# One attention kernel with experts: the softmax weights are normalised by ScalarE, not by VectorE

## The chip, the core and the metric

One core of a Trainium2 chip runs the whole program in one launch. The metric is the device time in microseconds (us), the median of several executions; lower is better.

## What is computed

Sixteen batches of 256 rows of 256 numbers, f32. The reference, cut to what matters:

```python
    # attention over 120 context rows, in a window around p_t
    score = jnp.einsum('nqh,hk,nlk->nql', decoder_h_t, W_a, encoder_outputs)   # decoder_h_t = layernorm(x)
    score = jnp.where(mask[:, None, :], -1000000000.0, score)
    align = jax.nn.softmax(score, axis=2)
    gauss = jnp.exp(-(idx[None, :] - p_t[:, None]) ** 2 / DEV_POW)
    align = align * gauss[:, None, :]
    context = jnp.einsum('nql,nlh->nqh', align, encoder_outputs)
    cat = jnp.concatenate([context, decoder_h_t], axis=2)
    return jnp.tanh(cat @ W_c.T)
    ...
    # then 8 experts, the best 2 for each row
    x = x + _L0_xcond_ref(ctx_1024, _layernorm(x, axis=-1), _lenS2, condB_pt, L0_xcond_W_a, L0_xcond_W_c)
    x = x + _L0_ffn_ref(_layernorm(x, axis=-1), L0_ffn_w12, L0_ffn_w3, L0_ffn_gate_w)
```

## The kernel before, in words

The program has two stages. The first goes over the batches in steps, `step(s)` for s = -1 to 15, and is written out for each engine by hand: every engine has its own instruction list, in the order of its own `step`, and semaphores (`s_...`) tie the lists together. A batch is 2 row tiles of 128 rows (QT = 2). In step s three batches are in work: n = s + 1 (its rows are turned and its keys made), a = s (its attention) and o = s - 1 (its new rows, `x + tanh(...)`, are finished, turned and given to the router). The second stage runs over slots of rows sorted by expert (from about 130 us to the end); its first parts are put into steps 14 and 15.

What happens to the attention weights of batch a, in the order of the data:
- TensorE makes the scores `psSE` (L1524); VectorE adds the mask and takes the minimum (`tS`, `tmin`, L1155).
- ScalarE makes `ex`, the exponentials, and their sums (L661), one instruction for each row tile.
- VectorE multiplies the sums by the rows' scale (`rs`, L1200) and takes the reciprocal `rinv` (L1207).
- `en` = `ex` times `rinv` (L1218), on VectorE, one instruction of 128x240 for both tiles.
- TensorE turns `en` (L1571), ScalarE copies the result as `eT` (L690), and TensorE multiplies it with the values `vg` (L1581). This product closes the step on TensorE; the next thing in its list is the next batch's scores.

TensorE's list in a step is: scores of a, keys of n (L1536), rows of n turned (L1591), in even steps from 4 on the numbering of the routed rows (L1622 to L1628), L1557 (the part of the output that needs no attention), new rows of o turned (`psX2T`, L1599), values of n (L1563), `en` turned (L1571), router of o (L1609, needs `h2T`), L1581 (needs `eT`).

ScalarE's list in a step is: tanh of o (L652), `ex` (L661), `kn` (L669), `hT` (L702), `h2T` (L679, the copy of the turned new rows), in some steps `high` (L643, a copy of 128x1024 of an expert's weights), `eT` (L690), `vg` (L693). The table SPLIT_AT says which steps have a `high`: 1, 2, 4, 6, 8, 10, 12 and 13. VectorE's `low` (L870), which takes the rest of the same weights, waits for it. In step 15 a table load for Silu and a stage copy stand between `h2T` and `eT`, in step 14 a stage copy.

VectorE's list has, before `rinv`, the sums for the scores, from step 4 on in even steps the routed rows' numbers (L987, waits for TensorE's `psP`), the sum of the new rows (`add_residual`, L1060), statistics of the rows to come (L1178, L1179), in odd steps from 3 on the first part of the routing, and in steps 0 to 2 at the end the masks (L858 to L865). After `en` come the statistics of the new rows (L1064 to L1076), whose `ve` GpSimd raises to a power (L584), then the rest of the routing and `low`.

Of the kernel before, what the change touches and what calls it, by code (L numbers as in the profile page):

```python
# [21 lines left out]
ACT = mybir.ActivationFunctionType  # L22
ALU = mybir.AluOpType
# [3 lines left out]
P = 128  # L27
NB = 16
QT = 2
D = 256  # L30
DC = D // P
L = 120
# [52 lines left out]
def here(n):  # L85

    return 0 <= n < NB


def after(n):  # L90

    return n + 1


def room(n, ring):

    return max(0, n + 1 - ring)


def group_ending(b):  # L100

    return next((i for i, g in enumerate(GROUPS) if g[-1] == b), None)
# [17 lines left out]
def powers(s):  # L120

    return s + 2
# [8 lines left out]
def build(nc, x_d, ctx_d, cond_d, len_d, wa_d, wc_d, w_d, gate_d, out_d):  # L131
# [4 lines left out]
    with ExitStack() as ctx:  # L136
        def sem(name):
            return ctx.enter_context(nc.semaphore(name))
# [30 lines left out]
        with ExitStack() as one:  # L169
# [25 lines left out]
            ex = sb("ex", [P, QT, L])  # L195
            en = sb("en", [P, QT, L])
# [39 lines left out]
            rinv = sb("rinv", [P, QT])  # L236
# [113 lines left out]
        s_ri = sem("s_ri")  # L350
        s_en = sem("s_en")
        s_eTp = sem("s_eTp")
# [283 lines left out]
        def _(act):  # L636
# [4 lines left out]
            def high(e):  # L641
                act.wait_ge(s_w3[e], 16)
                act.activation(w3[:, e, 0, :], w3[:, e, 1, :].bitcast(F32), ACT.Copy).then_inc(s_whi, 1)  # L643

            def step(s):
                o, a, n = s - 1, s, s + 1
                if here(o):
                    act.wait_ge(s_o, after(o))
                    act.wait_ge(s_rstd, powers(o - 1))
                    act.wait_ge(s_x2, room(o, 1))  # L650
                    for j in range(QT):
                        t = act.activation(th[:, j, :], psO[:, j, 0:D], ACT.Tanh,  # L652
                                           scale=rstd[:, (o - 1) % RR, j:j + 1])
                    t.then_inc(s_th, 1)
                if s == NB - 1:
                    round_x(0)
                if here(a):
                    act.wait_ge(s_t, after(a))
                    act.wait_ge(s_en, room(a, 1))
                    for j in range(QT):  # L660
                        e = act.activation(ex[:, j, :], tS[:, j, :], ACT.Exp, bias=tmin[:, j:j + 1], scale=-1.0,  # L661
                                           accum_out=rsum[:, j:j + 1])
                    e.then_inc(s_ex, 1)
                if here(n):
                    if n == 0:
                        keep_rows(n)
                    act.wait_ge(s_k, after(n))
                    act.wait_ge(s_s, room(n, 1))
                    act.activation(kn[:, :, :], psK, ACT.Copy, scale=-1.0).then_inc(s_kn, 1)  # L669
                    if n >= 1:  # L670
                        keep_rows(n)
                if s == -1:
                    act.wait_ge(s_gdev, 2)
                    act.activation(gauss[:, :], gdev[:, :], ACT.Exp, scale=-1.0 / DEV_POW).then_inc(s_gauss, 1)
                    act.wait_ge(s_gauss, 1)
                if here(o):
                    act.wait_ge(s_x2T, after(o))
                    act.wait_ge(s_g, room(o, 1))
                    act.activation(h2T[:, :, :, :], psX2T[:, :, :, :], ACT.Copy).then_inc(s_h2T, 1)  # L679
                if s == NB - 1:  # L680
                    act.activation(unused[:, :], ident[:, 0:1], ACT.Silu)
                    stage_high(0, 1)
                if s in SPLIT_AT:
                    high(SPLIT_AT[s])
                if s == NB - 2:
                    stage_high(0, 0)
                if here(a):
                    act.wait_ge(s_eTp, after(a))
                    act.wait_ge(s_o, room(a, 1))
                    act.activation(eT[:, :, :], psSE[0:L, 2:4, :], ACT.Copy).then_inc(s_eT, 1)  # L690
                if here(n):
                    act.wait_ge(s_v, after(n))
                    act.activation(vg[:, n % 2, :], psV[0:L, :], ACT.Copy, scale=gauss[:, n:n + 1]).then_inc(s_vg, 1)  # L693
                if s == NB - 1:
                    silu(0, 0)
                if group_ending(s - 2) is not None:
                    gates(group_ending(s - 2))

            def keep_rows(n):
                act.wait_ge(s_xT, after(n))  # L700
                act.wait_ge(s_o, room(n, 2))
                act.activation(hT[:, n % 2, :, :, :], psXT[:, :, :, :], ACT.Copy).then_inc(s_hT, 1)  # L702

            def gates(g):
                act.wait_ge(s_dm, after(g))
                act.activation(half[:, :], dm[:, :], ACT.Tanh, scale=0.5).then_inc(s_half, 1)
# [14 lines left out]
            def stage_high(j, h):  # L721
                if j == 0 and h == 0:
                    act.wait_ge(s_w12, 16 * NE)
                    act.wait_ge(s_etab, 3)
                if j == 0 and h == 1:
                    act.wait_ge(s_v, after(NB - 1))
                if j == EARLY and h == 0:
                    act.wait_ge(s_tab, 1)
                e = act.value_load(entry(j, 1), min_val=0, max_val=NE - 1)
                if j >= PAIRS + 1:  # L730
                    act.wait_ge(s_h, 2 * (j - 2) + 1 + h)
                elif 1 <= j < PAIRS:
                    act.wait_ge(s_h, 2 * (j - 1) + 1 + h)
                act.activation(staged(j, h)[:, 0, :, :],  # L734
                               w12[:, ds(e, 1), :, h * PAIR:(h + 1) * PAIR].rearrange("p a b c -> p (a b) c"),
                               ACT.Copy).then_inc(s_sthi, 1)

            def round_x(i):
                act.wait_ge(s_xtp, after(i))
                if i >= 2:  # L740
                    act.wait_ge(s_h, 2 * (i - 1))
                n = PAIR if paired(i) else P
                act.activation(xt2[:, i % 2, 0, :, 0:n], psX0 if i == 0 else psX[:, :, 0:n], ACT.Copy).then_inc(s_xhi, 1)  # L743

            def silu(j, h):
                act.wait_ge(s_h, 2 * j + 1 + h)
                if j >= 1:
                    act.wait_ge(s_hlo, 2 * (j - 1) + 1 + h)
                act.activation(sil[:, h, :, :], psH[h][:, :, 0, :], ACT.Silu).then_inc(s_sil, 1)  # L749
# [38 lines left out]
            for s in range(-1, NB):  # L788
                step(s)
# [48 lines left out]
        def _(dve):  # L838
# [304 lines left out]
            def step(s):  # L1143
                o, a, n, m = s - 1, s, s + 1, s - 2
# [5 lines left out]
                if here(a):  # L1150
# [3 lines left out]
                    for j in range(QT):  # L1154
                        t = dve.tensor_tensor_reduce(out=tS[:, j, :], in0=psSE[:, j, 0:L], in1=bias[:, a, :],  # L1155
                                                     scale=rstd[:, (a - 1) % RR, j:j + 1], scalar=BIG,
# [51 lines left out]
                if here(n):  # L1208
# [3 lines left out]
                    one = dve.tensor_scalar(ve[:, 0:2], mv[:, :, 1:2].rearrange("p a b -> p (a b)"), EPS, None, ALU.add)  # L1212
                    if not here(o):
                        one.then_inc(s_ve, 1)
                if here(a):
                    dve.wait_ge(s_ri, after(a))
                    dve.wait_ge(s_eTp, room(a, 1))
                    dve.tensor_tensor(en[:, :, :], ex[:, :, :], rinv[:, :].unsqueeze(2).to_broadcast([P, QT, L]),  # L1218
                                      ALU.mult).then_inc(s_en, 1)
                if here(o):  # L1220
                    new_statistics(o)
                if route:
# [51 lines left out]
            for s in range(-1, NB):  # L1274
                step(s)
# [549 lines left out]
```

## Time and profile before

| | before |
|---|---|
| median of 3 runs | 468.21 us (467.98 to 468.94) |
| the profiled execution | 468.26 us, span of its instructions 466.4 us |
| TensorE busy, matmuls | 450.3 us (97%) |
| VectorE busy | 345.9 us (74%) |
| ScalarE busy | 280.6 us (60%) |
| GpSimd busy | 213.5 us (46%) |
| chain that ended last | PE 88%, DVE 7%, DMA 1%, ACT 1% |

PE is TensorE's matmuls and PEld its weight loads, DVE is VectorE, ACT is ScalarE, POOL is GpSimd. A weight load may start while the matmul ahead of it still runs, so the start of the first load of a group tells when TensorE went on to that group. A row's duration goes to the end of its last write; the next instruction of the same engine may start before that. The share of busy time is a mean over two stages with different needs; the first ends near 130 us.

### The profile page before, as it was taken

The page shows a single profiled execution, that of the slowest core. Times are in us where ns is not written, and L with a number is a line of the kernel's source. Part 1 is how long each engine was busy: PE and PEld are TensorE (multiplying, and loading weights), DVE is VectorE, ACT ScalarE, POOL GpSimd, SP SyncE. Part 2 cuts the span into 40 slices and gives each one's busy share as a digit, 9 for nine tenths or more (in the row PEclk, how much of TensorE's full clock was granted, in tenths as well). Part 3 has the DMA queues.
Part 4 walks back from the last instruction along what each step waited for, and adds up shares of the span by engine and source line. Part 5 has one row for each costly group of instructions (what it writes and reads, how often), then busy time and mean ns, then how long its engine had stood idle before and what let it go on. Part 6 is the DMA issues. An engine that isn't in the chain of part 4 may idle for free.

```text
span 466.4 us, 11091 instructions
## 1 busy us (share of the span) xinstructions
PE 450.3 (97%) x3500; PEld 432.4 (93%) x3500; DVE 345.9 (74%) x922; ACT 280.6 (60%) x529; POOL 213.5 (46%) x184
## 2 busy tenths in 40 slices
PE   5999999999999998999999999999999999999994
PEld 5898999999899998999999999999999999998883
DVE  5898787778888888676777677677767767766871
ACT  2556556556676656665666666566666656666771
POOL 3122676678657486524333422432342244255842
PEclk9999999999999999999999999999999999999998
DMA  7786778986343485523523442353244234223413
GB/s 237 251 278 168 277 251 290 311 292 202 107 138 103 69 246 130 103 48 50 91 39 58 74 68 48 51 88 51 48 72 71 48 51 80 36 37 61 56 22 36
DMA packets 39688, 55.21 MB, mean 118 GB/s; under 512 B 4432, under 2 KB 35280, under 8 KB 38608
## 3 DMA queue, kind: packets, MB, share of 16 engines
q1 hardware_dynamic: 25776, 35.49, 24.6%
q0 software_dynamic: 13296, 18.23, 23.1%
q8 instruction: 30, 0.49, 0.5%
q10 hardware_dynamic: 560, 0.79, 0.5%
q14 instruction: 26, 0.21, 0.2%
HBM read 29.44 MB, written 25.05 MB: 117 GB/s over the span
## 4 chain that ended last, share of the span: by engine, by line
PE 88%; DVE 7%; DMA 1%; ACT 1%; issue 1%; POOLq 0%; SPq 0%; ACTq 0%; DVEq 0%
PE psY L1687 19%; PE psHa L1664 19%; PE psHb L1664 19%; PE psO L1557 5%; PE psO L1581 3%; PE psX L1647 3%; PE psSE L1524 2%; PE psR L1609 2%; PE psKV L1536 2%; PE psKV L1563 2%; PE psHb L1701 2%; PE psHa L1701 2%; PE psY L1750 2%; DMA leni<-length 1%; PE psX2T L1599 1%
## 5 line engine op out<-in xcount | busy, mean ns | idle before, releaser
L598 POOL DMA_INDIRECT out_rows<-yb,meta x71 | 115.6, 1628 | 174.8 <-ACT yb L762 135.7
L1110 DVE TENSOR_TENSOR stage<-w,stage 128x1024 fp32r<-128x1024 f32 x70 | 85.7, 1225 | 31.7 <-ACT stage L734 31.3
L1664 PE MATMUL psHb<-xt,stage 128*128 128x256 f32 x768 | 99.7, 286 | 0.4 <-ACT th L713 0.4
L1664 PE MATMUL psHa<-xt,stage 128*128 128x256 f32 x768 | 97.7, 283 | 1.0 <-DVE xt L1100 1.0
L1687 PE MATMUL psY<-w,ht 128*128 x768 | 97.8, 283 | 0.7 <-DVE ht L1120 0.4
L1664 PEld LDWEIGHTS psHa<-xt,stage 128*128 128x128 f32 x768 | 94.4, 192 | 1.2 <-DVE xt L1100 1.2
L1687 PEld LDWEIGHTS psY<-w,ht 128*128 128x128 f32 x768 | 94.5, 192 | 1.1 <-issue 1.1
L1664 PEld LDWEIGHTS psHb<-xt,stage 128*128 128x128 f32 x768 | 93.9, 191 | 0.5 <-issue 0.5
L571 POOL DMA_INDIRECT expert_rows<-x,idx x64 | 65.1, 1017 | 37.1 <-DVE idx L996 21.4
L734 ACT ACTIVATE stage<-w 128x1024 fp32r x70 | 74.0, 1059 | 6.9 <-issue 2.9
L1116 DVE TENSOR_TENSOR sil<-sil,psHb 128x512 f32<-128x512 f32 x32 | 22.0, 687 | 43.1 <-ACT sil L749 43.1
L749 ACT ACTIVATE sil<-psHb 128x512 f32<-128x512 f32 x32 | 19.1, 597 | 55.3 <-PE psHb L1664 55.3
L762 ACT ACTIVATE yb<-psY,meta 128x256 f32<-128x256 f32 x71 | 30.3, 472 | 30.6 <-PE psY L1687 22.7
L1120 DVE TENSOR_TENSOR ht<-sil,ht 128x512 fp32r<-128x512 f32 x64 | 43.8, 685 | 0.7 <-ACT ht L755 0.7
L755 ACT ACTIVATE ht<-sil 128x512 fp32r<-128x512 f32 x64 | 39.5, 617 | 4.9 <-DVE sil L1116 4.9
L584 POOL TENSOR_TENSOR rstd<-ve,mhalf 128x4 f32<-128x4 f32 (+1 forms) x18 | 20.6, 1143 | 35.8 <-DVE ve L1076 25.3
L1557 PE MATMUL psO<-wc,hT 128*128 128x256 f32 x128 | 30.9, 384 | 0.3 <-DVE wc L1267 0.2
L749 ACT ACTIVATE sil<-psHa 128x512 f32<-128x512 f32 x32 | 19.1, 597 | 19.1 <-PE psHa L1664 19.1
L1557 PEld LDWEIGHTS psO<-wc,hT 128*128 128x128 f32 x128 | 23.0, 190 | 3.2 <-DVE wc L1267 0.4
L1100 DVE TENSOR_TENSOR xt<-psX,xt 128x512 fp32r<-128x512 f32 (+1 forms) x38 | 24.3, 639 | 1.1 <-ACT xt L743 0.6
L1088 DVE TENSOR_SCALAR xb<-xb 128x256 f32<-128x256 f32 x66 | 24.2, 408 | 0.0
L1116 DVE TENSOR_TENSOR sil<-sil,psHa 128x512 f32<-128x512 f32 x32 | 21.8, 680 | 1.1 <-ACT sil L749 1.1
(204 smaller groups left out, 634.6 us busy)
## 6 DMA issues: line engine op xcount, KB each, us to landing
xb<-expert_rows SPq DMA_DIRECT2D x32, 272.0 KB, 3.5
w<-w_experts SPq DMA_DIRECT2D x8, 1024.0 KB, 7.6
w<-w_experts SPq DMA_DIRECT2D x8, 512.0 KB, 5.4
out_rows<-x SPq DMA_DIRECT2D x16, 256.0 KB, 3.1
x<-x_in SPq DMA_DIRECT2D x15, 256.0 KB, 4.2
expert_rows<-tail SPq DMA_DIRECT2D x9, 272.0 KB, 3.4
cx<-context SPq DMA_DIRECT2D x16, 120.0 KB, 4.0
out_rows<-yb,meta POOLq DMA_INDIRECT x71, 4.2
```

The costliest lines, as they stand in the source:

```text
L571: pool.indirect_dma_start(xs, bass.IndirectOffsetOnAxis(ap=idx[:, g % IR, k, tile:tile + 1], axis=0), xt[:, b % XR, j, :], None).then_inc( ...
L598: pool.indirect_dma_start(out_d, bass.IndirectOffsetOnAxis(ap=meta[:, k % MR, h, NE:NE + 1].bitcast(I32), axis=0), yb[:, k % 2, h, :], Non ...
L734: act.activation(staged(j, h)[:, 0, :, :], w12[:, ds(e, 1), :, h * PAIR:(h + 1) * PAIR].rearrange("p a b c -> p (a b) c"), ACT.Copy).then_ ...
L749: act.activation(sil[:, h, :, :], psH[h][:, :, 0, :], ACT.Silu).then_inc(s_sil, 1)
L755: act.activation(ht[:, 0, 2 * h:2 * h + 2, :], sil[:, h, :, :], ACT.Copy).then_inc(s_hhi, 1)
L762: act.activation(yb[:, k % 2, h, :], psY[:, h, :], ACT.Copy, scale=meta[:, k % MR, h, ds(e, 1)]).then_inc(s_yb, 1 if paired(k) else 2)
L1110: dve.tensor_tensor(staged(j, h)[:, 1, :, :], w12[:, ds(e, 1), :, h * PAIR:(h + 1) * PAIR].rearrange("p a b c -> p (a b) c"), staged(j, h) ...
L1116: dve.tensor_tensor(sil[:, h, :, :], sil[:, h, :, :], psH[h][:, :, 1, :], ALU.mult).then_inc(s_hid, 1)
L1120: dve.tensor_tensor(ht[:, 1, 2 * h:2 * h + 2, :], sil[:, h, :, :], ht[:, 0, 2 * h:2 * h + 2, :].bitcast(F32), ALU.subtract).then_inc(s_hlo, 1)
L1557: pe.matmul(psO[:, j, 0:D], hT[:, a % 2, j, c, :], wc[:, DC + c, :], start=c == 0, stop=False)
L1664: mm = pe.matmul(psH[h][:, m, side, :], stage[h][:, wpart, 2 * c + side, m * P:(m + 1) * P], xt2[:, j % 2, xpart, c, :], start=n == 0, sto ...
L1687: mm = pe.matmul(psY[:, h, :], ht[:, hpart, c, h * P:(h + 1) * P], w3_flat[:, ds(w + (wpart * W3 + c * D), D)], start=c == 0 and h == 0 an ...
```

## The change

The one VectorE instruction that makes `en` goes. In its place ScalarE makes `en`, one scaled copy for each row tile, in its list between `hT` and `h2T`; it waits there for `rinv` and for the turning of the batch before. Two of the program's semaphores change hands with it: `s_en` is now raised by ScalarE, and `s_ri` is awaited there.

```diff
@@ scalar, step(s), ahead of the copy of the new rows
+                if here(a):
+                    act.wait_ge(s_ri, after(a))
+                    act.wait_ge(s_eTp, room(a, 1))
+                    for j in range(QT):
+                        e = act.activation(en[:, j, :], ex[:, j, :], ACT.Copy, scale=rinv[:, j:j + 1])
+                    e.then_inc(s_en, 1)
                 if here(o):
                     act.wait_ge(s_x2T, after(o))
                     act.wait_ge(s_g, room(o, 1))
@@ vector, step(s)
-                if here(a):
-                    dve.wait_ge(s_ri, after(a))
-                    dve.wait_ge(s_eTp, room(a, 1))
-                    dve.tensor_tensor(en[:, :, :], ex[:, :, :], rinv[:, :].unsqueeze(2).to_broadcast([P, QT, L]),
-                                      ALU.mult).then_inc(s_en, 1)
                 if here(o):
                     new_statistics(o)
```

ScalarE's list in a step with a `high` (step 4; `w<-w` is `high`), before:

```order
L661 ACTIVATE ex,rsum<-tS,tmin 128x120 x2
L669 ACTIVATE kn<-psKV 128x240
L702 ACTIVATE hT<-psXT 128x512
L679 ACTIVATE h2T<-psX2T 128x512
L643 ACTIVATE w<-w 128x1024
L690 ACTIVATE eT<-psSE 120x256
L693 ACTIVATE vg<-psKV,gauss 120x256
```

and with the change (lines behind it have moved by six):

```order
L661 ACTIVATE ex,rsum<-tS,tmin 128x120 x2
L669 ACTIVATE kn<-psKV 128x240
L708 ACTIVATE hT<-psXT 128x512
L680 ACTIVATE en<-ex,rinv 128x120 x2
L685 ACTIVATE h2T<-psX2T 128x512
L643 ACTIVATE w<-w 128x1024
L696 ACTIVATE eT<-psSE 120x256
```

The two `en` stand ahead of `h2T`, `high` and `eT`; nothing else has changed places.

VectorE's list around `rinv` in an even step, before:

```order
L1200 TENSOR_TENSOR rs<-rsum,rstd 128x2
L1207 RECIPROCAL rinv<-rs 128x2
L1212 TENSOR_SCALAR ve<-mv 128x2
L1218 TENSOR_TENSOR en<-ex,rinv 128x240
L1064 BN_STATS bst<-x 128x6
L1065 BN_STATS bst<-x 128x6
```

and with the change:

```order
L1206 TENSOR_TENSOR rs<-rsum,rstd 128x2
L1213 RECIPROCAL rinv<-rs 128x2
L1218 TENSOR_SCALAR ve<-mv 128x2
L1070 BN_STATS bst<-x 128x6
L1071 BN_STATS bst<-x 128x6
```

The statistics of the new rows follow `ve` at once.

## Rows read from the trace of the kernel before

**Rows 1.** Busy us by stretch: PE, PEld, DVE, ACT, POOL, PEclk, DMA share, GB/s.

```profile
37.00:130.00 93.00, 92.09 (x659) 84.14 (x658) 74.87 (x405) 55.05 (x150) 61.48 (x60) 1.00 0.73 240
```

**Rows 2.** The waits: who waited for whom, us in total, times, longest.

```profile
DVE tS L1155 <- PE psSE L1524: 11.1, 12, 1.2
...
PEld psSE L1571 <- DVE en L1218: 2.0, 4, 0.7
...
PE psSE L1571 <- DVE en L1218: 0.6, 2, 0.3
```

**Rows 3.** Groups by line: out<-in, shapes, xcount | busy us, mean ns | idle.

```profile
L652 ACT ACTIVATE th<-psO,rstd 128x256 f32<-128x256 f32 x30 | 12.6, 471 | 13.0 <-PE psO L1581 13.0
L661 ACT ACTIVATE ex<-tS,tmin 128x120 f32<-128x120 f32 x32 | 12.4, 387 | 15.2 <-DVE tmin L1155 15.2
L669 ACT ACTIVATE kn<-psKV 128x240 f32<-128x240 f32 x16 | 5.6, 349 | 1.3 <-PE psKV L1536 1.3
L1218 DVE TENSOR_TENSOR en<-ex,rinv 128x240 f32<-128x240 f32 x16 | 6.6, 412 | 0.0
```

**Rows 4.** Timeline, step 12: start us, us, engine, line, operation [idle before, releaser].

```profile
104.41 0.14 DVE L1207 RECIPROCAL rinv<-rs 128x2 f32<-128x2 f32 x1
104.50 0.60 ACT L679 ACTIVATE h2T<-psX2T 128x512 f32<-128x512 f32 x1 [1.47 <-PE psX2T L1599]
104.59 0.41 DVE L1218 TENSOR_TENSOR en<-ex,rinv 128x240 f32<-128x240 f32 x1
104.99 1.05 ACT L643 ACTIVATE w<-w 128x1024 fp32r<-128x1024 f32 x1
105.27 0.97 PEld L1609 LDWEIGHTS psR<-gw,h2T 128*128 128x128 f32 x8
105.94 0.38 ACT L690 ACTIVATE eT<-psSE 120x256 f32<-120x256 f32 x1
106.37 0.73 PEld L1581 LDWEIGHTS psO<-vg,eT 120*128 120x128 f32 x4
```

**Rows 5.** Timeline, step 11.

```profile
96.27 0.16 DVE L1207 RECIPROCAL rinv<-rs 128x2 f32<-128x2 f32 x1
...
97.04 0.60 ACT L679 ACTIVATE h2T<-psX2T 128x512 f32<-128x512 f32 x1 [1.13 <-PE psX2T L1599]
```

**Rows 6.** Timeline, steps 2, 6 and 10: the reciprocal and the copy of the new rows.

```profile
29.50 0.17 DVE L1207 RECIPROCAL rinv<-rs 128x2 f32<-128x2 f32 x1
29.56 0.60 ACT L679 ACTIVATE h2T<-psX2T 128x512 f32<-128x512 f32 x1
...
59.56 0.17 DVE L1207 RECIPROCAL rinv<-rs 128x2 f32<-128x2 f32 x1
59.84 0.60 ACT L679 ACTIVATE h2T<-psX2T 128x512 f32<-128x512 f32 x1 [1.48 <-PE psX2T L1599]
...
89.62 0.60 ACT L679 ACTIVATE h2T<-psX2T 128x512 f32<-128x512 f32 x1 [1.50 <-PE psX2T L1599]
89.69 0.17 DVE L1207 RECIPROCAL rinv<-rs 128x2 f32<-128x2 f32 x1
```

**Rows 7.** Timeline, step 3.

```profile
37.01 0.59 ACT L679 ACTIVATE h2T<-psX2T 128x512 f32<-128x512 f32 x1
...
37.46 0.16 DVE L1207 RECIPROCAL rinv<-rs 128x2 f32<-128x2 f32 x1
...
38.28 0.97 PEld L1609 LDWEIGHTS psR<-gw,h2T 128*128 128x128 f32 x8
```

**Rows 8.** Timeline, step 15.

```profile
126.70 0.16 DVE L1207 RECIPROCAL rinv<-rs 128x2 f32<-128x2 f32 x1
126.75 0.60 ACT L679 ACTIVATE h2T<-psX2T 128x512 f32<-128x512 f32 x1 [1.02 <-PE psX2T L1599]
...
129.85 0.39 ACT L690 ACTIVATE eT<-psSE 120x256 f32<-120x256 f32 x1
...
130.43 0.73 PEld L1581 LDWEIGHTS psO<-vg,eT 120*128 120x128 f32 x4
```

## The prediction, made before the changed kernel was run

> **What bounds the kernel now.** I read the stretches first. From 37 to 130 us, steps 3 to 15 of the stage that the change touches, TensorE is busy 92.09 of 93.00 us at a granted clock of 1.00, the upper of its two levels, 2.4 GHz [rows 1]. So it is TensorE that sets the end, and anything that makes it wait in a step is lost for good: the step's last product (L1581) comes later, the next scores come later with it, and the other engines follow them. Then the waits: TensorE waited for `en` six times in the whole kernel, four of them with its weight loads (2.0 us together) and two with the products (0.6) [rows 2]. The two kinds may overlap; 2.0 to 2.6 us is all that an earlier `en` could ever give, and the question is whether a step has slack for a later one.
>
> Then I followed one step in the timeline, step 12, which has a `high` (a ScalarE copy of expert weights) in it [rows 4]. ScalarE copies the new rows (`h2T`) from 104.50, starts `high` at 104.99, the transposed weights `eT` at 105.94, and ends that at 106.32. TensorE loads `eT` at 106.37, 0.05 us later. TensorE's router products had ended their loads at 105.27 + 0.97 = 106.24. So at this place it is already ScalarE's queue that releases TensorE: **h2T, high, eT is a chain without slack.** The reader should see that each of the three starts 0.10 us before the one ahead of it ends (104.50 + 0.60 against 104.99; 104.99 + 1.05 against 105.94): they run back to back, and the engine's idle time, large as it is over the whole kernel, lies elsewhere in the step.
>
> **The change, part by part.**
>
> *Removed:* one VectorE multiplication per batch, 16 in all, 412 ns each [rows 3], some 0.33 us of its queue with the overlap of its neighbours. I cost this at nothing. What follows on VectorE are the statistics of the new rows, whose result goes to GpSimd and is wanted a step later, and then `low`, which waits for ScalarE's `high`, an instruction that now comes later. What VectorE does next for TensorE are the next scores' sums (L1155), and those wait for TensorE in 12 of 16 steps, 11.1 us in all [rows 2]. If that cover were gone, the 16 x 0.33 = 5.3 us would be the most that could come back.
>
> *Added:* two ScalarE copies of 128x120 per batch, scaled by a per-partition number, 32 in all. The trace has no such copy. The nearest row is `ex`, 128x120 from SBUF to SBUF with a per-partition bias: 387 ns [rows 3]. With the overlap of 0.10 us the queue moves on by 0.287 us for one, **0.57 us for two**, and the second ends 0.29 + 0.39 = 0.68 us after the first began. The bounds: from above `th`, 256 elements with a scale, 471 ns, so 0.37 for one and 0.74 for two. From below `kn`, 240 elements without one, 349 ns; taking off 120 elements at the slope between it and the 512 of `h2T` (597 ns; 0.91 ns an element) leaves 0.24 us, so 0.14 for one and 0.28 for two. I take `ex`, which has the same shape and memories.
>
> *The wait that is added:* ScalarE now stands still for `rinv` (release 0.05 us after its end, as for `eT` above), and behind it on its queue are `h2T`, `high`, `eT`. So `h2T` can't start before **end of rinv + 0.05 + 0.57**. The cost of a step is by how much that is later than its start now, where the chain behind it has no slack.
>
> The steps with a `high` are 1, 2, 4, 6, 8, 10, 12, 13:
> - Step 12 [rows 4]: rinv ends 104.55, so h2T starts 105.17 in place of 104.50: 0.67 us.
> - Step 2 [rows 6]: rinv ends 29.67, h2T 30.29 in place of 29.56: 0.73.
> - Step 6 [rows 6]: rinv ends 59.73, h2T 60.35 in place of 59.84: 0.51. Steps 4 and 8 show the same pattern: 3 x 0.51 = 1.53.
> - Step 10 [rows 6]: rinv ends 89.86, h2T 90.48 in place of 89.62: 0.86.
> - Steps 1 and 13 are as step 11 [rows 5]: in odd steps TensorE doesn't number rows between the scores and L1557, VectorE doesn't wait for those numbers (L987), and rinv is early. In step 11 it ends 96.43, and h2T could start 97.05 against 97.04 now. Nothing. The same holds for steps 5, 7, 9.
>
> Together 0.67 + 0.73 + 1.53 + 0.86 = 3.79 us.
>
> Two steps without `high` are late too, since VectorE reaches `rinv` late in them (masks are made ahead of it in one, rows of experts normalised in the other). Step 3 [rows 7]: rinv ends 37.62, h2T starts 38.24 in place of 37.01 and ends 38.84, and the router can load at 38.89 in place of 38.28: 0.61. Step 14 shows the same pattern: 2 x 0.61 = 1.22.
>
> Step 15 [rows 8]: rinv ends 126.86, h2T starts 127.48 in place of 126.75, 0.73 later; behind it are the Silu table, a stage copy and eT, which ends at 130.24 while TensorE loads it at 130.43, a slack of 0.19. At most 0.54; I take 0.45, because the copies ahead of eT may hide a little more.
>
> `en` itself: in step 12 it would end at 105.28, in place of 105.00; the transposes start that much later, but the products behind them wait for h2T or eT anyway, so this is inside the numbers above and not added.
>
> **Sum:** 3.79 + 1.22 + 0.45 = 5.46 us. Against the profiled execution, 468.26 us, that is **473.7 us**, 1.2% more. The profiled execution is 0.05 above the median of the runs shown, which changes nothing. The phase of the experts starts that much later and is otherwise as before: no queue of DMAs is passed, no transfer is moved, and it hangs on TensorE and on counts of the same events.
>
> The price enters nine steps: with the lower bound it is 9 x 0.29 = 2.6 less (471.1), with the upper 9 x 0.17 = 1.5 more (475.2), and the odd steps, with no slack left for h2T, may add a few tenths.
>
> **What the skill says for and against.** The traces show that the same numbers take 0.41 us on VectorE and by the estimate 0.68 on ScalarE. The Trainium skill, "ScalarE: Activation LUTs", section "Rules for kernel authors", says to multiply on VectorE and not on ScalarE; it argues by the time per element, in bf16, and here the type is f32. By that rule, taken as a rule on the one operation, the sum would be the second rival's, 469.9. The other way, "Perfetto Trace Analysis", section "Optimizing Scalar/DVE Operations" of the Trainium skill, says that work may be moved from VectorE to ScalarE where VectorE is saturated; that would make the third rival true, 466.3, and by the rows the sum is the forecast's.
>
> **The rivals.**
>
> 1. *The chain has slack that I don't see:* in the eight `high` steps eT may be awaited only by coincidence with the end of the router products (106.24 against 106.32 in step 12). Against it: a router that starts 0.4 us later doesn't give that back. If all of it were hidden: 468.3, no change.
>
> 2. *Only the later `en` counts,* not what stands behind it. It comes 0.68 - 0.41 = 0.27 us later, and costs where TensorE waited for it, six times [rows 2]: 1.6 us, 469.9. It holds if h2T isn't held up, that is if rinv came 0.62 us ahead of h2T's start. That is so in the odd steps [rows 5] and not in the others [rows 4, 6].
>
> 3. *VectorE is what TensorE waits for (the faster side).* VectorE is busy 74.87 of 93.00 us [rows 1]. If its queue, shorter by 0.33 us a batch, brings `rinv` and the scores' sums forward, the waits for `en` shrink. The place would be steps 2 and 3, where VectorE makes the masks, and step 14; the price is at most the 2.0 us of [rows 2], so 466.3. It decides from the point where VectorE is not idle before L1155 and `low` doesn't wait for `high`. Against it: removed work behind `rinv` in a step can help only the next one, and in between stands `low`, which ScalarE now releases later.
>
> 4. *ScalarE becomes the limit of every step:* if a copy costs what `th` does and the wait for rinv more than 0.05, the odd steps lose too, 6 x 0.2 = 1.2 over the upper bound, and more where tanh of the next step is pushed back: some 477.
>
> **How the numbers follow.** A measurement of this kernel tells 0.2% (0.9 us) from no change. My forecast, with its bounds 471.1 to 475.2: 0.84. Rival 1 (same): 0.03. Rival 2 (slower, 469.9): 0.05. Rival 3 (faster): 0.03. Rival 4 (slower, 477): 0.05. So faster 0.03, same 0.03, slower 0.94. The range goes from the lower bound, 471.1, to 476.0, between the upper bound and rival 4, for the tenths of the odd steps.
>
> **What the profile after will show.** Right: `en` on ScalarE x32 at about 0.38 us, waits of ScalarE for VectorE's rinv; h2T 0.5 to 0.9 us later within the even steps from 2 and in step 3; TensorE's weights for L1581 waiting for eT in the `high` steps and its router for h2T in 3 and 14; TensorE busy as long as now and idle some 5 us more, all before 135 us; the stage of the experts as long as now. Wrong: a wait of the router or of L1581 that doesn't grow, or idle time of TensorE in the stage of the experts, or h2T that starts where it did because rinv comes earlier.

## The result, and the profile after

The changed kernel takes 473.91 us (median of 5 runs, 473.73 to 474.24) against 468.21 before: a ratio of 1.012, 95% interval 1.0108 to 1.0132. The forecast was 473.7 us.

The page of the changed kernel, its head (busy us, share of the span, instructions) and TensorE's clock in 40 slices:

```profile
span 472.0 us, 11107 instructions
PE 453.6 (96%) x3500; PEld 433.0 (92%) x3500; DVE 340.7 (72%) x906; ACT 290.9 (62%) x561; POOL 214.0 (45%) x184
...
PEclk9999999999999999999999999999999999999998
```

The span is 5.6 us longer, VectorE has 5.2 us less to do and ScalarE 10.3 more. The clock is as before. Where the time lies is seen by stretches (columns as in [rows 1]):

```profile
37.00:135.00 98.00, 95.10 (x664) 84.70 (x663) 71.67 (x395) 62.93 (x178) 64.13 (x60) 1.00 0.70 227
135.00:472.00 337.00, 327.04 (x2652) 320.30 (x2650) 242.60 (x424) 210.22 (x337) 143.11 (x95) 0.99 0.39 71
```

The last 337.0 us answer to the last 336.4 of before. Nearly the same weight loads (84.70 us against the 84.14 of [rows 1]) now need 98 us in place of 93: the time came in the first stage. The loads are the better measure here than the matmuls, whose rows run on into a wait: for the same wait for `en` in step 14 the weight loads show 0.99 us and the matmuls 0.58. The waits of TensorE's weight loads up to 137 us, and two of VectorE's and ScalarE's in the whole kernel, those that answer to [rows 2]:

```profile
PEld psSE L1572 <- ACT en L680: 4.3, 9, 1.0
PEld psR L1610 <- issue: 2.8, 8, 0.4
PEld psO L1582 <- ACT eT L696: 2.3, 8, 0.7
...
ACT en L680 <- DVE rinv L1213: 14.6, 15, 2.2
...
DVE tS L1161 <- PE psSE L1525: 14.0, 12, 1.7
...
DVE w L876 <- ACT w L643: 7.4, 8, 1.3
```

Nine waits for `en` in place of four, eight of the router, eight for `eT`. The profile names no one for the router's waits; its loads start 0.12 us after the end of `h2T` in the even steps from 2 to 14 and 0.07 after it in step 3, so I put them down to `h2T`. ScalarE now stands 14.6 us waiting for `rinv`. VectorE has gained nothing for anyone: it waits longer for the scores (14.0 us against 11.1) and now for `high` in all eight steps (7.4 us), where it did so in two before (1.3).

The price of the two copies, the row that answers to [rows 3], and step 12, which answers to [rows 4]:

```profile
L680 ACT ACTIVATE en<-ex,rinv 128x120 f32<-128x120 f32 x32 | 10.9, 387 | 14.6 <-DVE rinv L1213 14.6
```

```profile
108.25 0.14 DVE L1213 RECIPROCAL rinv<-rs 128x2 f32<-128x2 f32 x1
108.42 0.68 ACT L680 ACTIVATE en<-ex,rinv 128x120 f32<-128x120 f32 x2 [1.56 <-DVE rinv L1213]
109.01 0.57 ACT L685 ACTIVATE h2T<-psX2T 128x512 f32<-128x512 f32 x1
109.15 0.19 PEld L1572 LDWEIGHTS psSE<-ident,en 128*120 128x120 f32 x2 [0.40 <-ACT en L680]
109.49 1.04 ACT L643 ACTIVATE w<-w 128x1024 fp32r<-128x1024 f32 x1
109.70 0.97 PEld L1610 LDWEIGHTS psR<-gw,h2T 128*128 128x128 f32 x8 [0.35 <-issue]
110.43 0.37 ACT L696 ACTIVATE eT<-psSE 120x256 f32<-120x256 f32 x1
110.85 0.73 PEld L1582 LDWEIGHTS psO<-vg,eT 120*128 120x128 f32 x4 [0.19 <-ACT eT L696]
```

The reader should follow ScalarE down the rows: it is released 0.03 us after `rinv` ends (108.39), makes the pair (0.59 us to the next start), then `h2T`, `high`, `eT`, each 0.1 us into the end of the one ahead. TensorE stops three times on the way, 0.40 for `en`, 0.35 for `h2T`, 0.19 for `eT`, and only the last counts for the step. Step 11, the odd step of [rows 5]:

```profile
100.18 0.68 ACT L680 ACTIVATE en<-ex,rinv 128x120 f32<-128x120 f32 x2 [0.55 <-DVE rinv L1213]
100.88 0.60 ACT L685 ACTIVATE h2T<-psX2T 128x512 f32<-128x512 f32 x1
101.33 0.36 PEld L1572 LDWEIGHTS psSE<-ident,en 128*120 128x120 f32 x2
101.65 0.97 PEld L1610 LDWEIGHTS psR<-gw,h2T 128*128 128x128 f32 x8
```

Here `en` could have let `h2T` start at 100.77 and it started at 100.88, by its own data (the turning of the new rows, `psX2T`, ended at 100.84): nothing is lost.

Taking in each step the start of the first weight load of the closing product (L1582, L1581 before), after less before, and of that the growth from step to step, gives the cost of each step. The change's column ends with 136.15 against the 130.43 of [rows 8], 5.72 us, to which step 0 (16.87 against 16.59) gives 0.28.

| step | forecast | the change | wait_only | work_only | even_on_act | odd_on_act | en_behind_h2T | high_late_after | high_late_before |
|---|---|---|---|---|---|---|---|---|---|
| 2 | 0.73 | 0.69 | 0.13 | 0.39 | 0.70 | 0.00 | 0.56 | 0.69 | 0.00 |
| 3 | 0.61 | 0.59 | 0.02 | -0.01 | -0.01 | 0.60 | 0.26 | 0.60 | 0.00 |
| 4 | 0.51 | 0.48 | 0.05 | 0.00 | 0.48 | 0.00 | 0.56 | 0.21 | -0.20 |
| 6 | 0.51 | 0.48 | 0.05 | 0.00 | 0.48 | 0.00 | 0.57 | 0.21 | -0.20 |
| 8 | 0.51 | 0.49 | 0.06 | 0.01 | 0.49 | 0.01 | 0.57 | 0.22 | -0.19 |
| 10 | 0.86 | 0.83 | 0.26 | -0.01 | 0.83 | 0.01 | 0.56 | 0.55 | -0.02 |
| 12 | 0.67 | 0.65 | 0.09 | 0.00 | 0.66 | 0.00 | 0.56 | 0.37 | -0.20 |
| 14 | 0.61 | 0.75 | 0.43 | 0.00 | 0.65 | 0.01 | 0.43 | 0.75 | 0.01 |
| 15 | 0.45 | 0.49 | -0.01 | 0.01 | 0.00 | 0.41 | 0.27 | 0.50 | 0.00 |
| 1, 5, 7, 9, 11, 13, each | 0 | 0.00 | 0.05 or less | 0.00 | 0.00 | 0.00 | 0.56 to 0.60 | 0.01 | 0.00 |

Step 0 is not in the table. Its shift went from -0.10 to +0.44 in kernels whose first step does just what it did before (work_only, odd_on_act), so the 0.28 of the change can't be put down to it.

### The profile page after: what moved, and what is told of

Same layout as the page of the kernel before. It is cut to its first block, busy times and chain, and to the rows that moved or that the text cites. A ratio compares the mean times of both kernels' runs of the same rounds, so it can differ in the third digit from the quotient of the medians.

```text
span 472.0 us, 11107 instructions
## 1 busy us (share of the span) xinstructions
PE 453.6 (96%) x3500; PEld 433.0 (92%) x3500; DVE 340.7 (72%) x906; ACT 290.9 (62%) x561; POOL 214.0 (45%) x184
## 4 chain that ended last, share of the span: by engine, by line
PE 83%; DVE 8%; ACT 4%; issue 3%; DMA 1%; POOLq 0%; ACTq 0%; DVEq 0%
PE psY L1688 19%; PE psHb L1665 19%; PE psHa L1665 18%; PE psO L1582 3%; PE psX L1648 3%; PE psKV L1537 3%; PE psSE L1525 3%; PE psO L1558 3%; PE psHb L1702 2%; PE psHa L1702 2%; PE psY L1751 2%; PE psR L1610 1%; PE psXT L1592 1%; PE psKV L1564 1%; DVE x L1066 1%
## 5 line engine op out<-in xcount | busy, mean ns | idle before, releaser
L571 POOL DMA_INDIRECT expert_rows<-x,idx x64 | 68.2, 1066 | 42.6 <-DVE idx L1002 26.9
L584 POOL TENSOR_TENSOR rstd<-ve,mhalf 128x4 f32<-128x4 f32 (+1 forms) x18 | 18.0, 1000 | 36.0 <-DVE ve L1082 25.3
```

The source lines that it names most:

```text
L571: pool.indirect_dma_start(xs, bass.IndirectOffsetOnAxis(ap=idx[:, g % IR, k, tile:tile + 1], axis=0), xt[:, b % XR, j, :], None).then_inc( ...
```

## The experiments

Nine kernels, in the order in which they ran. The time is the median; ratios are to the kernel before on the same chip.

**The wait alone (wait_only).**

In the kernel before, ScalarE's step, ahead of `h2T`:

```diff
+                if here(a):
+                    act.wait_ge(s_ri, after(a))
                 if here(o):
                     act.wait_ge(s_x2T, after(o))
```

> The kernel before, en still on VectorE, with ScalarE's wait for rinv put ahead of its copy of the new rows (h2T), and no copies. My theory (wait and work add up ahead of h2T, and a step costs what h2T is late): h2T moves only where rinv plus release is later than its start before. From the rows of before: step 2 +0.16 us, step 10 +0.29, step 12 +0.10, steps 3 and 14 under 0.05 each at the router, others nothing. Sum 0.6 us: 468.8, against 473.9 of the change. Rival, that a standing ScalarE is the cost by itself: most of the 5.7 us is here, 472 or more. Rival, that only the later en costs: en is not later, 468.2.

Ratio 1.0017 (1.0000 to 1.0034), 469.65 against 468.39 us; by the profiled executions the span is 0.9 longer. By the table 1.2 us, twice what I expected and a fifth of the change's cost: steps 2, 10 and 12 paid 0.13, 0.26 and 0.09. What I had not expected is step 14, 0.43. There TensorE was released by `eT`, and ahead of `eT` stands the stage copy, which starts 0.95 us after `h2T` (the router alone was 0.08 late):

```profile
121.22 0.60 ACT L681 ACTIVATE h2T<-psX2T 128x512 f32<-128x512 f32 x1 [2.15 <-DVE rinv L1209]
122.17 1.06 ACT L736 ACTIVATE stage<-w 128x1024 fp32r x1 [0.36 <-issue]
123.14 0.37 ACT L692 ACTIVATE eT<-psSE 120x256 f32<-120x256 f32 x1
...
123.56 0.73 PEld L1583 LDWEIGHTS psO<-vg,eT 120*128 120x128 f32 x4 [0.31 <-ACT eT L692]
```

**The work alone (work_only).**

In the kernel before, in the same place, with `spare` a new tile that nobody reads:

```diff
+            spare = sb("spare", [P, QT, L])
...
+                if here(a):
+                    for j in range(QT):
+                        act.activation(spare[:, j, :], ident[:, 0:L], ACT.Copy, scale=ident[:, j:j + 1])
                 if here(o):
                     act.wait_ge(s_x2T, after(o))
```

> The kernel before, with two more ScalarE copies of 128x120 per batch in the place of the change (a constant is copied, with a per-partition scale, to a spare tile), which wait for nothing. My theory: in the steps from 4 on ScalarE stands idle for 0.7 to 1.5 us before h2T, and the 0.58 us of the two copies fit in. Only step 2, where h2T follows hT without idle time, is late, by some 0.5. Sum 0.5 us: 468.7. Rival, that ScalarE's additional work is the cost: 16 x 0.58 = 9 us at most, and in the steps with high 8 x 0.58 = 4.6, so 472.8.

Ratio 0.9997 (0.9983 to 1.0012), 468.35 us. Step 2 paid 0.39, all others nothing. Step 12 shows where the copies went:

```profile
103.19 0.67 ACT L679 ACTIVATE spare<-ident 128x120 f32<-128x120 f32 x2
104.77 0.60 ACT L683 ACTIVATE h2T<-psX2T 128x512 f32<-128x512 f32 x1 [0.91 <-PE psX2T L1603]
```

The idle time ahead of `h2T` shrank from 1.47 us [rows 4] to 0.91. So neither the wait nor the work makes the 5.7 us. By the table they cost 1.2 and 0.4 us by themselves; together they cost it all, since the work can start only when the wait is over, and the idle time lies ahead of that. No run has both of them with `en` left on VectorE, so what the later `en` costs by itself is not measured alone; in step 12 of the change it is covered, since behind the wait for `en` the router waits another 0.35 us for `h2T`.

**By parity (even_on_act, odd_on_act).**

ScalarE makes `en` in the even steps and VectorE in the odd ones (in odd_on_act the 0 and the 1 are exchanged):

```diff
-                if here(a):
+                if here(a) and a % 2 == 0:
                     act.wait_ge(s_ri, after(a))
...
-                if here(a):
+                if here(a) and a % 2 == 1:
                     dve.wait_ge(s_ri, after(a))
```

> en on ScalarE in the even steps only, on VectorE in the odd ones. My theory: the even steps carry their measured shifts, 0.28 + 0.69 + 0.48 + 0.48 + 0.49 + 0.83 + 0.65 + 0.75 = 4.65 us: 472.9. If the price were one for each moved multiplication, half of 5.7: 471.1.

> The complement: en on ScalarE in the odd steps only. My theory: steps 3 and 15 alone pay, 0.59 + 0.49 = 1.08 us: 469.3. Price by number: 471.1. If VectorE's shorter queue brought something anywhere, it would be seen here: under 468.2.

472.59 us (1.0079, 1.0055 to 1.0103) and 469.15 us (1.0010, 0.9998 to 1.0023). The second time alone can't be told from no change; its step table can, by 0.60 and 0.41 us in steps 3 and 15. The steps carry their own price: the two columns of the table put together give the change's, to 0.1 us in each step. Eight multiplications taken off VectorE in the odd steps brought nothing in return, neither there nor in the step behind.

**en behind h2T (en_behind_h2T).** ScalarE's `en`, with its waits, stands after `h2T` and ahead of `high`.

```diff
+                if here(o):
+                    act.wait_ge(s_x2T, after(o))
+                    act.wait_ge(s_g, room(o, 1))
+                    act.activation(h2T[:, :, :, :], psX2T[:, :, :, :], ACT.Copy).then_inc(s_h2T, 1)
                 if here(a):
                     act.wait_ge(s_ri, after(a))
...
                     e.then_inc(s_en, 1)
-                if here(o):
-                    act.wait_ge(s_x2T, after(o))
-                    act.wait_ge(s_g, room(o, 1))
-                    act.activation(h2T[:, :, :, :], psX2T[:, :, :, :], ACT.Copy).then_inc(s_h2T, 1)
```

> The change with ScalarE's en behind h2T in place of ahead of it (still ahead of high and eT). My theory: h2T isn't held by rinv any more, but en is, by h2T, and eT follows. Steps with high and even: high still starts 0.58 us later, so about 0.57 as now; odd steps 1, 5, 7, 9, 11, 13: en can start only when h2T leaves ScalarE, 0.5 us after h2T's start, and ends 0.7 us later than the turning of en wants it, some 0.6 each; steps 3 and 14 some 0.25. Sum 8 us: 476.5. Rival, that the cost is h2T held by the wait for rinv: with that gone 468.2 to 469.8.

476.59 us, 1.0172 (1.0158 to 1.0187). The place that the change chose is the better one. The odd steps from 1 to 13, but for step 3, now pay 0.56 to 0.60 each. Step 11:

```profile
102.92 0.60 ACT L679 ACTIVATE h2T<-psX2T 128x512 f32<-128x512 f32 x1 [1.25 <-PE psX2T L1600]
103.41 0.67 ACT L684 ACTIVATE en<-ex,rinv 128x120 f32<-128x120 f32 x2
...
104.12 0.19 PEld L1572 LDWEIGHTS psSE<-ident,en 128*120 128x120 f32 x2 [0.79 <-ACT en L684]
```

`rinv` had ended at 102.19; `en` stood behind `h2T` until 103.41, and TensorE waited 0.79 us for it.

**high behind eT (high_late_after, high_late_before).** In steps 4, 6, 8, 10 and 12, in the changed kernel and in the one before.

```diff
+LATE = (4, 6, 8, 10, 12)
...
-                if s in SPLIT_AT:
+                if s in SPLIT_AT and s not in LATE:
                     high(SPLIT_AT[s])
...
                     act.activation(vg[:, n % 2, :], psV[0:L, :], ACT.Copy, scale=gauss[:, n:n + 1]).then_inc(s_vg, 1)
+                if s in LATE:
+                    high(SPLIT_AT[s])
```

> The change, with high moved behind eT and vg on ScalarE in steps 4, 6, 8, 10, 12. My theory: high is what passes the 0.5 to 0.8 us of a late h2T on to eT. Without it the router products end the wait: in step 12 0.30 us later than before the change in place of 0.65, in step 6 0.15 in place of 0.48. Some 0.35 less in each of five steps, 1.7 us: 472.2. Rival, that eT isn't on the path (the router is): 473.9.

> The kernel before, with high moved behind eT and vg in the same five steps. My theory: in these steps TensorE waits for eT 0.13 us past the end of the router's loads, where it goes on 0.08 before that end in the others; so 0.2 us less in each of five steps: 467.2. Rival (my rival 1 turned round: eT comes just in time by coincidence and releases nothing): 468.2. A third way: VectorE's low, released 0.9 us later, pushes the next scores' sums: slower than 468.2.

The changed kernel: 472.53 us, 1.0087 (1.0072 to 1.0101) of the kernel before, 1.4 us less than the change, by the times and by the table. Five steps cost 0.21, 0.21, 0.22, 0.55 and 0.37 in place of 0.48, 0.48, 0.49, 0.83 and 0.65: 0.27 to 0.28 less in each, where I had expected 0.35. So `high` hands the late `h2T` on to `eT`, and the router, which waits for `h2T` itself, is the next to end.

The kernel before: 467.63 against 468.42 us on that chip, 0.9984 (0.9975 to 0.9992), which is faster than both kernels of this case by a little. Four steps gained 0.20 us each. Step 12:

```profile
104.09 0.60 ACT L681 ACTIVATE h2T<-psX2T 128x512 f32<-128x512 f32 x1 [1.48 <-PE psX2T L1603]
105.17 0.39 ACT L692 ACTIVATE eT<-psSE 120x256 f32<-120x256 f32 x1 [0.48 <-PE psSE L1575]
105.46 0.47 ACT L695 ACTIVATE vg<-psKV,gauss 120x256 f32<-120x256 f32 x1
105.81 1.06 ACT L645 ACTIVATE w<-w 128x1024 fp32r<-128x1024 f32 x1
...
104.87 0.97 PEld L1613 LDWEIGHTS psR<-gw,h2T 128*128 128x128 f32 x8
105.76 0.73 PEld L1585 LDWEIGHTS psO<-vg,eT 120*128 120x128 f32 x4
```

The closing product now loads 0.08 us before the router's loads end (105.84), where in [rows 4] it loaded 0.13 after that. Step 10 gained only 0.02: in the kernel before, its closing product had loaded at 91.49, already 0.06 before the end of the router's loads (90.58 + 0.97 = 91.55), so there `eT` held it back by 0.02 us at most:

```profile
90.58 0.97 PEld L1609 LDWEIGHTS psR<-gw,h2T 128*128 128x128 f32 x8
91.06 0.38 ACT L690 ACTIVATE eT<-psSE 120x256 f32<-120x256 f32 x1
```

VectorE's `low` started 1.2 us later within these steps, not 0.9, and `rinv` ended 0.32 to 0.40 us later in the odd steps behind them (5, 7, 9, 11 and 13). No step lost anything by it. So the third way of the expectation sets in, but stays inside the slack of a kernel in which `h2T` doesn't wait for `rinv`.

**Two more copies, ahead of the wait and behind it (spare_ahead, spare_behind).**

In the changed kernel, spare_ahead:

```diff
+                if here(a):
+                    for j in range(QT):
+                        act.activation(spare[:, j, :], ident[:, 0:L], ACT.Copy, scale=ident[:, j:j + 1])
                 if here(a):
                     act.wait_ge(s_ri, after(a))
```

In spare_behind the same three lines stand after `e.then_inc(s_en, 1)`, ahead of `h2T`.

> The change with two more ScalarE copies per batch (a constant to a spare tile), put ahead of the wait for rinv. My theory: ScalarE stands idle there until rinv comes (0.5 us in odd steps, 1.5 in even ones), and only step 2, where rinv finds hT just done, is late by some 0.3: 474.2. Rival, that the amount of ScalarE's work counts: as the run below.

> The change with the same two copies put behind en, still ahead of h2T. My theory: the price of the second pair is the whole 0.58 in steps 2, 3, 4, 6, 8, 10, 12, 14, 15 (9 x 0.58 = 5.2), and the odd steps now pay too, since their slack of 0.1 at h2T and 0.1 to 0.2 at the router is used up: steps 5, 7, 9, 11 some 0.35 each, 1 and 13 some 0.3 each, together 2.0. Sum 7.2 over the change: 481.1. If the price went with the number of copies it would be 5.7 more, 479.6; if slack were left, less than that.

Ahead of the wait: 474.52 us, 1.0129 (1.0110 to 1.0148), 0.6 more than the change, which the interval doesn't separate from it. By the steps it is 0.5: step 2 grew from 0.69 to 0.95 and step 0 from 0.28 to 0.67, and steps 14 and 15 were 0.15 shorter together. Behind it: 485.09 us (484.75 to 488.40), 1.0379 (1.0338 to 1.0419), 11.2 more by the medians. So the same two copies cost next to nothing in one place and more than the change itself in the other.

I had expected 7.2 of those 11.2. Step by step, steps 2, 3, 4, 6, 8, 10 and 12 grew by 0.56 to 0.58 over the change, as expected, steps 7 and 13 by 0.33 and 0.48, steps 1, 14 and 15 by 0.18, 0.47 and 0.49; but steps 5, 9 and 11 by 1.62, 1.63 and 1.84, where 0.35 was expected. The stretches from closing product to closing product, steps 4 to 11, with the PEclk column before the last two:

```profile
43.30:50.95 7.65, 6.85 (x54) 5.98 (x52) 4.17 (x21) 5.44 (x16) 3.40 (x4) 1.00 0.53 151
50.95:59.80 8.85, 8.85 (x50) 8.25 (x51) 6.37 (x37) 5.43 (x16) 6.28 (x6) 0.81 0.74 250
59.80:68.50 8.70, 7.90 (x59) 6.93 (x58) 4.61 (x23) 5.70 (x18) 4.86 (x6) 1.00 0.58 173
...
84.75:93.60 8.85, 8.85 (x50) 8.31 (x51) 6.37 (x37) 5.34 (x16) 5.52 (x6) 0.81 0.84 267
...
102.70:111.70 9.00, 9.00 (x50) 8.09 (x50) 6.49 (x39) 5.21 (x17) 4.63 (x6) 0.81 0.85 299
```

In steps 5, 9 and 11 the granted clock is 0.81 on the mean, where it is 1.00 in the others shown. The 0.81 is a mean of the two levels: in step 5 it was 0.51 while the scores and keys ran, the lower level (1.2 GHz), and 1.00 before and after.

```profile
51.70:55.20 3.50, 3.50 (x17) 3.41 (x16) 1.50 (x8) 1.41 (x5) 2.89 (x3) 0.51 0.55 221
...
51.70 1.96 PEld L1529 LDWEIGHTS psSE<-kn,hT 128*128 128x128 f32 x8
53.55 1.76 PEld L1541 LDWEIGHTS psKV<-cx,wa 128*128 128x128 f32 x8
55.22 0.47 PEld L1596 LDWEIGHTS psXT<-ident,x 128*128 128x128 f32 x4
```

The eight weight loads of the scores took 1.96 us, where they take 1.08 in the kernel before and in the change, and those of the keys 1.76 in place of 0.97: 1.67 us more. Of that 1.3 to 1.5 us show in each of the three steps beyond the expectation, 4 us in all: 7.2 + 4 = 11.2. By the steps the growth is 11.0 and 0.2 in step 0, so the sum closes to some 0.2 us, the steps that paid less than expected against those that paid more.

## Why the prediction was right, point by point

- **The chain h2T, high, eT has no slack:** shown. In the even steps from 2 to 12 a step cost what `h2T` was late in it, to 0.03 us (step 12: 0.68 and 0.65). In step 3, which has no `high`, it cost what the router was late, 0.59, while `h2T` was 1.22 late. Moving `high` off the chain took back 0.27 to 0.28 us in each of five steps of the change, and 0.20 in four of the kernel before. Rival 1, that eT came just in time by coincidence, is refuted by that gain of 0.20 us in four steps. In step 10 it was true, to 0.02 us.
- **The price of the pair:** the copy took 387 ns, as `ex` did. (The Trainium skill, "ScalarE: Activation LUTs", section "What ACT_TABLE_LOAD costs", gives 186 ns and 0.833 ns an element, 93 ns more for a scale from memory and 93 ns of overlap: by it an estimate of 379 ns and 0.29 us to the next start, and the trace agrees with 387 ns and 0.59 us for two.) In the sum, the pair took 0.59 us of the queue in place of 0.57, the release 0.03 in place of 0.05. The two small errors cancelled: 0.62 us was forecast from the end of `rinv` to `h2T`, and 0.62 is in step 12.
- **The steps:** nine were named. The sum over them was 5.46; measured 5.45. Each is within 0.04, but for step 14. That the sums agree to 0.01 is luck: seven steps came out 0.02 to 0.04 shorter, 0.19 together, and steps 14 and 15 were 0.18 longer.
- **Step 14 was mis-sized:** 0.61 forecast, 0.75 measured. The router's part was nearly right: its loads started 0.65 us later within the step. The other 0.10 came by `eT`, which I had not reckoned with: "Step 14 shows the same pattern" left out the stage copy that stands ahead of `eT` there. Before, then with the change:

```profile
120.48 1.06 ACT L734 ACTIVATE stage<-w 128x1024 fp32r x1 [0.32 <-issue]
120.88 0.97 PEld L1609 LDWEIGHTS psR<-gw,h2T 128*128 128x128 f32 x8
121.45 0.37 ACT L690 ACTIVATE eT<-psSE 120x256 f32<-120x256 f32 x1
122.16 0.73 PEld L1581 LDWEIGHTS psO<-vg,eT 120*128 120x128 f32 x4
```

```profile
125.32 0.57 ACT L685 ACTIVATE h2T<-psX2T 128x512 f32<-128x512 f32 x1
126.01 1.06 ACT L740 ACTIVATE stage<-w 128x1024 fp32r x1
126.97 0.37 ACT L696 ACTIVATE eT<-psSE 120x256 f32<-120x256 f32 x1
127.39 0.73 PEld L1582 LDWEIGHTS psO<-vg,eT 120*128 120x128 f32 x4
```

Before, `eT` ended at 121.82 and the closing product loaded at 122.16, so there were some 0.3 us of slack; `h2T` was 1.27 late. After, `eT` ended at 127.34 and TensorE loaded 0.05 later. The stage copy started 0.69 us after `h2T` here, 0.48 after it in even_on_act and spare_ahead, which have the same ScalarE list from `en` on in this step and paid 0.65, and 0.95 in wait_only, where I had under 0.05 for this step and 0.43 was measured. So 0.65 is the router and the rest is when the stage copy starts; what it waits for, no row shows.
- **Step 15** was 0.49 in place of 0.45, under its bound of 0.54. Of that, 0.08 is `rinv`, which ended that much later in this step of the change than before; in odd_on_act it didn't, and the step cost 0.41.
- **VectorE's time was worth nothing:** shown by the steps of odd_on_act, where none came out shorter by more than 0.01 us, and by the wait of `low` for `high`, 7.4 us in eight steps. That refutes rival 3. The Trainium skill's advice to move work to ScalarE ("Perfetto Trace Analysis", section "Optimizing Scalar/DVE Operations") is tied to a VectorE that is saturated, and at 74.87 of 93.00 us, with waits for TensorE in 12 of 16 steps [rows 1, 2], it wasn't.
- **Rival 2, that only the later `en` counts,** gave 469.9 and missed what stands behind it. `en` was late enough to stop TensorE's weight loads nine times, but of step 12's three waits the last alone set the end.
- **Rival 4** didn't come true. In the change, `h2T` had a slack of 0.10 to 0.11 us in steps 5 to 13 and of 0.36 in step 1. Step 11 had none by the forecast (97.05 against 97.04), and in odd_on_act it had none and still cost nothing; in the change `rinv` ended 0.12 us earlier in that step. That is not VectorE's shorter list, since it was so in wait_only too, where that list is as before. spare_behind shows how near the rival was: with 0.58 us more each of the odd steps pays.
- **TensorE's busy time** was to stay. By the matmuls it grew by 3.3 us, by the weight loads by 0.6; the forecast holds for the loads only.

## What to carry to other kernels

An operation that is moved to an idler engine is priced by what stands behind it in that engine's list, not by its own duration: take the end of what it waits for, add the queue time of the moved work, and compare with the time at which the next instruction starts in the kernel as it is. Idle time ahead of a wait can't pay for work behind the wait. And where one long copy that nobody awaits soon stands in such a chain, moving it behind the short one that is awaited is worth a try: here it gave 1.4 us in the changed kernel and 0.8 in the one before.

## What I had not expected of the hardware

This is about TensorE's clock. With 4.3 + 2.8 + 2.3 = 9.4 us of waits of its weight loads in the first stage, the granted clock of the changed kernel stayed at 1.00 from 37 to 135 us. With another 0.58 us of copies ahead of `h2T` in each step it was 0.95 from 37 to 147 us, and in three whole steps 0.81. It is no accident of one execution: over the whole program the mean granted clock was 0.979 to 0.985 in all four runs of spare_behind, and 0.995 or more in every run of the other kernels.

```profile
37.00:147.00 110.00, 103.56 (x682) 92.61 (x681) 72.82 (x400) 71.59 (x207) 61.75 (x61) 0.95 0.63 204
```

Ahead of the slow step 5 TensorE's matmuls had stood for 7.65 - 6.85 = 0.80 us in step 4. But step 7 followed a step with the same 0.80 us (8.70 - 7.90) and was not slow, so these rows don't tell what decides, and no run here was made to find out. What they show is that a kernel with more standing can pay more than the time it stands: three steps of spare_behind paid 1.3 to 1.5 us more, at the lower clock. That the standing brought the clock down is likely, but not shown.
